# Cross-attention with a mixture of experts: a new order of the attention slots and another placement of the experts' operands

### What does this kernel compute?

```python
x = x + tanh(g_xattn) * attention(layernorm(x), ctx, mask)   # 16 heads of 32, rotary q and k
x = x + tanh(g_ffn) * experts(layernorm(x))
# attention: softmax(Q K^T / sqrt(32), masked) V, then W_o
# B, S, D = 8, 224, 512; the context has 750 rows of 512
# experts: 8, inner size 2048, float32
logits = xn @ gate_w.T;  affinity = softmax(logits)
gating, idx = top_k(affinity over S, 56)            # each expert picks 56 rows of each batch
h = silu(x_in @ w_gate.T) * (x_in @ w_up.T);  x_e = h @ w_down.T
out[b, idx] += gating * x_e
```

### What was edited?

It reorders the slots of attention, makes fewer pieces of the value products, asks for keys one pair of slots earlier, moves other loads and small steps to other slots, distributes the tiles that VectorE empties anew (15 a batch, 16 before), splits the first three weight units of the experts inside attention's end, takes the first gather's indices from PSUM directly, waits for each gathered part alone, and gives the buffers other places, so that the experts' streamed weights lie at the start of a 128-byte line and xs and h 64 bytes behind it.

```diff
+LINE = 32
+TOP_EDGE, MID_EDGE = 16, 16
...
-        c_hi = [sb(st, f"c_hi{j}", [P, DC, SK], F32R) for j in range(2)]
+        c_hi = [sb(st, f"c_hi{j}", [P, DC, SK + LINE // 2], F32R) for j in range(2)]   # c_lo too
...
-VPART = KC // (HG - 1)
+V_CHUNKS = {1: (0, KC), 7: (0, KC), 10: (0, 4), 11: (4, KC), 13: (0, 4), 15: (4, KC)}
-DVE_TILES = {0: (0, 1, 2), 1: (1,), 2: (1,), 6: (1, 2), 7: (0, 1), 8: (0,), 10: (2,), 11: (1,), 12: (1,), 13: (0,), 14: (0,), 15: (1,)}
+DVE_TILES = {0: (0,), 1: (0, 1), 2: (1,), 3: (1,), 4: (0, 1), 6: (1,), 8: (0,), 9: (1,), 11: (0, 1), 12: (0,), 14: (1,), 15: (0,)}
...
 # attention, SyncE
-                        if t + 6 < H:
-                            if not first or t + 6 >= KSLOTS:
-                                load_k(b, t + 6)
+                        if t + KSLOTS < H:
+                            load_k(b, t + KSLOTS)
...
 # attention, ScalarE
-                            if pc < QC:
-                                next_exp(pc)
+                            if pc == 0:
+                                for qc in range(QC):
+                                    next_exp(qc)
...
 # attention, TensorE: the body of a slot
                         turn_rows(b, t, 0)
-                        if t % HG:
-                            last_values()
+                        next_scores(0)
                         turn_rows(b, t, 1)
-                        next_scores(0)
                         next_scores(1)
                         turn_rows(b, t, 2)
...
+                        if t in V_CHUNKS:
+                            last_values()
...
 # end of attention, ScalarE
+                    for u in range(LEAD):
+                        act.wait_ge(first.w_in[u], 16)
+                        nc.scalar.activation(first.w_hi[u][:], first.w_raw[u][:], ACT.Copy).then_inc(first.whi_done, 1)
 # end of attention, VectorE
                     norm_2(b)
+                    low_w(0)
                     dve.wait_ge(rest_made, R_USES * b + R_XNT + 2)
                     nc.vector.tensor_copy(xT[:, 1], m_ps[1][:, 1, 0:2 * S]).then_inc(rest_free, 1)
+                    low_w(1)
+                    low_w(2)
                     logits(b)
...
 # experts, placement
-        h_hi = sb(st, "h_hi", [P, IC, SLOTS], F32R)
-        sb(st, "w_raw_place", [P, NRAW, UNIT])
-        w_hi = [sb(st, f"ws_hi{j}", [P, UNIT], F32R) for j in range(NRAW)]
+        sb(st, "first_place", [P, 3 * NRAW, UNIT])
+        w_raw, w_hi, w_lo = first.w_raw, first.w_hi, first.w_lo
+        sb(st, "half_line", [P, LINE // 2])
         xs_hi, xs_lo = sb(st, "xs_hi", [P, DC, SLOTS], F32R), sb(st, "xs_lo", [P, DC, SLOTS], F32R)
...
+        h_hi, h_lo = sb(st, "h_hi", [P, IC, SLOTS], F32R), sb(st, "h_lo", [P, IC, SLOTS], F32R)
...
 # experts, VectorE, before the first gather
+                nc.vector.tensor_copy(gather_i, gu_ps[0][0:RP, RG * E:2 * RG * E] ...).then_inc(gidx_done, 1)
...
-                for u in range(LEAD):
-                    split_w(0, u)
                 split_x(0)
...
 # experts, TensorE
-                    pe.wait_ge(gathered, 16 * RG * (e + 1))
-                    for c in range(DC):
-                        for g in range(RG):
+                    for g in range(RG):
+                        pe.wait_ge(gathered[g], 16 * (e + 1))
+                        for c in range(DC):
                             mm = nc.tensor.transpose(gu_ps[c][:, g * RP:g * RP + RP], xg[:, g, c * P:c * P + P], ident[0:RP, 0:RP])
...
-                    if u == 0:
-                        pe.wait_ge(xlo_done, DC * (e + 1))
...
+                            if u == 0 and k == 0:
+                                pe.wait_ge(xlo_done, DC * e + c + 1)
```

More of the change, by code:

```diff
@@ L70 @@
 F_XT, F_Q, F_USES = 0, 2, 4
+@dataclass
+class First:
+    w_raw: object
+    w_hi: object
+    w_lo: object
+    w_in: object
+    whi_done: object
+    wlo_done: object
 @dataclass
@@ L139, in program @@
         gains = sb(top, "gains", [P, 2])
-        w_in = [sem(f"w_in{j}") for j in range(NRAW)]
+        sb(top, "top_edge", [P, TOP_EDGE])
         with ExitStack() as mid:
@@ L151, in program @@
             with ExitStack() as late:
-                sb(late, "below", [P, IC * SLOTS - E_OVER * (KC // 2) * PAIR])
-                w_raw = [sb(late, f"w_raw{j}", [P, UNIT]) for j in range(NRAW)]
+                sb(late, "below", [P, FIRST - E_OVER * (KC // 2) * PAIR])
+                first = First(
+                    w_raw=[sb(late, f"w_raw{j}", [P, UNIT]) for j in range(NRAW)],
+                    w_hi=[sb(late, f"ws_hi{j}", [P, UNIT], F32R) for j in range(NRAW)],
+                    w_lo=[sb(late, f"ws_lo{j}", [P, UNIT], F32R) for j in range(NRAW)],
+                    w_in=[sem(f"w_in{j}") for j in range(NRAW)], whi_done=sem("whi_done"),
+                    wlo_done=[sem(f"wlo_done{j}") for j in range(NRAW)])
             ks = sb(mid, "ks", [3 * WAYS, KSLOTS, SK], F32R)
@@ L170, in program @@
                 v_stored=[sem(f"v_stored{k}") for k in range(KC // VT)])
+            sb(mid, "mid_edge", [P, MID_EDGE])
             project_context(nc, sem, sb, ps, both, ctxT, wk, wv, wq, x, maskq, gx, gf, consts, rotations, kd, vd, cst, gains)
             attend(nc, sem, sb, ps, both, x, maskq, wo, gatew, kd, vd, xn_rows, out, cst, ident,
-                   cos, sin, gains, gate_all, row_all, wstream, w_raw, w_in)
-        experts(nc, sem, sb, ps, w_raw, w_in, wstream, xn_rows, out_rows, cst, ident, gains, gate_all, row_all)
+                   cos, sin, gains, gate_all, row_all, wstream, first)
+        experts(nc, sem, sb, ps, first, wstream, xn_rows, out_rows, cst, ident, gains, gate_all, row_all)
 def project_context(nc, sem, sb, ps, both, ctxT, wk, wv, wq, x, maskq, gx, gf, consts, rotations, kd, vd, cst, gains):
@@ L183, in project_context @@
         w_lo = sb(st, "w_lo", [P, 2, DC, D], F32R)
+        c_hi = [sb(st, f"c_hi{j}", [P, DC, SK + LINE // 2], F32R) for j in range(2)]
+        c_lo = [sb(st, f"c_lo{j}", [P, DC, SK + LINE // 2], F32R) for j in range(2)]
         graw = sb(st, "graw", [P, 2])
@@ L605, in attend @@
 def attend(nc, sem, sb, ps, both, x, maskq, wo, gatew, kd, vd, xn_rows, out, cst, ident,
-           cos, sin, gains, gate_all, row_all, wstream, w_raw, w_in):
+           cos, sin, gains, gate_all, row_all, wstream, first):
     with ExitStack() as st:
@@ L617, in attend @@
         sm = sb(st, "sm", [QP, SR, QC, SK])
+        e_t = [sb(st, f"e_t{j}", [KP, KC // 2, PAIR]) for j in range(E_OVER, 2 * HG)] + both.e_t
         least, sums = sb(st, "least", [QP, KSLOTS, QC]), sb(st, "sums", [QP, 2, QC, HG])
         parts, spread = sb(st, "parts", [QP, 2, QC * HG]), sb(st, "spread", [QP, 2, QC, P])
-        e_t = [sb(st, f"e_t{j}", [KP, KC // 2, PAIR]) for j in range(E_OVER, 2 * HG)] + both.e_t
         c_r, cx = sb(st, "c_r", [P, S]), sb(st, "cx", [P, NG, S])
@@ L727, in body @@
                     for t in range(0, H, 2):
-                        if t + 6 < H:
-                            if not first or t + 6 >= KSLOTS:
-                                load_k(b, t + 6)
[L731 to L744, removed]
+                        if t == KSLOTS and first:
                             for k in range(KC // VT):
@@ L748, in body @@
                                 hold(k_stored[k], 16 * B * NG // 2)
-                        if t == 12 and not last:
-                            load_v(b + 1, 0)
+                        if t + KSLOTS < H:
+                            load_k(b, t + KSLOTS)
+                        elif not last:
+                            load_k(b + 1, t + KSLOTS - H)
+                        if t == 2 and not first:
+                            load_res(b - 1)
+                        if t == 4:
+                            load_v(b, 1)
+                        if not last:
+                            if t == 6:
+                                load_x(b + 2)
+                            if t == 8:
+                                load_mq(b + 1)
+                            if t == 14:
+                                load_v(b + 1, 0)
+                        if t == 10 and first:
+                            sp.dma_start(wo_sb[:], wo).then_inc(att_in, 16)
+                            sp.dma_start(gw_sb[:], gatew).then_inc(att_in, 16)
                 def end():
@@ L755, in end @@
                     for u in range(NRAW):
-                        sp.dma_start(w_raw[u][:], wstream[u]).then_inc(w_in[u], 16)
+                        sp.dma_start(first.w_raw[u][:], wstream[u]).then_inc(first.w_in[u], 16)
                     sp.wait_ge(x_in, 16 * (B + 1))
@@ L820, in body @@
                         if not last:
[L821 to L825, removed]
+                            if t in (2, 4):
+                                sines(b + 1, t // 2 - 1)
+                            if t == 6:
                                 stack_q(b + 1, 0)
                                 stack_q(b + 1, 1)
+                            if t == 10:
```

(62 more changed lines are left out.)

50 lines of the change are left out of this document (25 added, 25 removed).

### What did one profiled run look like?

One profiled execution on the slowest core, in us unless ns is written; L12 is line 12 of the kernel. 1 busy time (PEld: TensorE's weight loads), 2 busy tenths in 40 slices (PEclk: granted clock), 3 DMA queues, 4 the chain that ended last, 5 costly groups with the idle time before them and its releaser, 6 DMA issues.

```text
span 1834.4 us, 28481 instructions
## 1 busy us (share of the span) xinstructions
PE 1740.8 (95%) x10502; PEld 1545.1 (84%) x10502; DVE 1038.9 (57%) x1786; ACT 839.2 (46%) x1482; POOL 235.4 (13%) x302
## 2 busy tenths in 40 slices
PE   7999999899999999983999999999999999999995
PEld 6898998677777877753999999999999999999995
DVE  6666667777887787754544535435445354453541
ACT  3223225777776877742433434424344243343430
POOL 0000002131231232122000102002020020010101
PEclk9999999999999999995999999999999999999998
DMA  6544547756755755523333535335343252353421
GB/s 242 224 173 186 189 156 220 182 126 153 178 147 135 183 150 134 141 87 96 115 104 103 150 109 143 103 103 151 106 121 127 106 149 104 101 150 109 124 92 20
DMA packets 76301, 251.90 MB, mean 137 GB/s; under 512 B 10784, under 2 KB 10784, under 8 KB 74928
## 3 DMA queue, kind: packets, MB, share of 16 engines
q1 hardware_dynamic: 64208, 216.55, 38.3%
q0 software_dynamic: 12000, 34.12, 7.9%
HBM read 188.01 MB, written 51.61 MB: 131 GB/s over the span
## 4 chain that ended last, share of the span: by engine, by line
PE 52%; POOL 1%; DVE 0%; issue 0%; DMA 0%; DVEq 0%; ACT 0%; POOLq 0%
PE gu_ps L1624 11%; PE gu_ps L1623 11%; PE gu_ps L1622 11%; PE y_ps L1641 6%; PE y_ps L1640 6%; PE y_ps L1639 6%; PE y_ps L1650 1%; PE gu_ps L1608 1%; POOL out L1482 0%; DMA xg<-xn_rows,gather_i 0%; POOL gather_i L1469 0%; POOL xg L1472 0%; DVE xs_lo L1557 0%; DVE y_cols L1584 0%; PE gu_ps L1668 0%
## 5 line engine op out<-in xcount | busy, mean ns | idle before, releaser
L1622 PE MATMUL gu_ps<-xs_hi,ws_hi 128*128 128x448 f32 x1024 | 370.3, 362 | 3.0 <-DVE xs_lo L1557 3.0
L1624 PE MATMUL gu_ps<-xs_hi,ws_lo 128*128 128x448 f32 x1024 | 371.9, 363 | 0.0
L1623 PE MATMUL gu_ps<-xs_lo,ws_hi 128*128 128x448 f32 x1024 | 371.8, 363 | 0.0
L1552 DVE TENSOR_TENSOR ws_lo<-w_raw,ws_hi 128x1024 fp32r<-128x1024 f32 x192 | 235.2, 1226 | 189.3 <-ACT ws_hi L1502 188.3
L1502 ACT ACTIVATE ws_hi<-w_raw 128x1024 fp32r<-128x1024 f32 x192 | 201.5, 1051 | 163.7 <-PE y_ps L1641 150.6
L1298 PEld LDWEIGHTS t_ps<-cst,sm 112*125 112x125 f32 x1536 | 205.0, 190 | 68.6 <-issue 29.3
L990 DVE CUSTOM_DVE_ANT_0 sm<-m_ps,mq 112x752 f32<-112x752 f32 x256 | 229.7, 935 | 34.2 <-PE m_ps L1282 33.8
L1298 PE MATMUL t_ps<-cst,sm 112*125 112x112 f32 x1536 | 233.3, 281 | 15.0 <-DVE e_t L998 11.3
L880 ACT ACTIVATE sm<-sm,least 112x752 f32<-112x752 f32 x256 | 234.7, 919 | 13.7 <-DVE least L990 12.7
L1622 PEld LDWEIGHTS gu_ps<-xs_hi,ws_hi 128*128 128x128 f32 x1024 | 192.0, 187 | 16.9 <-issue 3.3
L1623 PEld LDWEIGHTS gu_ps<-xs_lo,ws_hi 128*128 128x128 f32 x1024 | 192.7, 188 | 14.6
(11 more groups left out here) (153 smaller groups left out, 2438.6 us busy)
## 6 DMA issues: line engine op xcount, KB each, us to landing
w_raw<-wstream SPq DMA_DIRECT2D x192, 512.0 KB, 3.5
ks<-k_split SPq DMA_DIRECT2D x192, 188.0 KB, 5.4
k_split<-k_split SPq DMA_DIRECT2D x32, 752.0 KB, 3.4
v_rows<-v_out SPq DMA_DIRECT2D x16, 750.0 KB
vs<-v_rows SPq DMA_DIRECT2D x16, 750.0 KB
c_raw<-ctxT SPq DMA_DIRECT2D x7, 1500.0 KB, 13.0
qs<-q_hi POOLq DMA_DIRECT2D x64, 112.0 KB, 5.1
mq_raw<-maskq SPq DMA_DIRECT2D x7, 656.2 KB, 10.9
```

The costliest lines, as they stand in the source:

```text
L1552: nc.vector.tensor_tensor(w_lo[s][:], w_raw[s][:], w_hi[s][:], ALU.subtract).then_inc(wlo_done[s], 1)
L1622: nc.tensor.matmul(o, w_hi[s][:, w], xs_hi[:, c], start=(c == 0), stop=False)
L1623: nc.tensor.matmul(o, w_hi[s][:, w], xs_lo[:, c], start=False, stop=False)
L1624: mm = nc.tensor.matmul(o, w_lo[s][:, w], xs_hi[:, c], start=False, stop=(c == DC - 1))
```

### What were the times without the change?

| what | value |
|---|---|
| median of 3 runs | 1837.83 us (1836.28 to 1838.93) |
| profiled execution, own time | 1836.25 us |
| its span | 1834.4 us |
| TensorE (PE) busy | 1740.8 us, 95% |
| VectorE (DVE) busy | 1038.9 us, 57% |
| ScalarE (ACT) busy | 839.2 us, 46% |
| GpSimd (POOL) busy | 235.4 us, 13% |
| PE busy, 300 to 800 us (attention) | 475.3 of 500 us |
| PE busy, 800 to 880 us (end of attention, top-k, first gather) | 45.3 of 80 us |
| PE busy, 1080 to 1400 us (experts) | 320.0 of 320 us |

### What was expected?

The prediction took TensorE to bound the kernel in both changed stages, attention and experts, with everything serial between them. Its terms summed as 1838 - 10 - 6 - 6 = 1816 us, with a range of 1802 to 1832.

### Faster or slower?

Run time went down by 2.6%.

The kernel after takes 1789.12 us (median of 4 runs, 1787.83 to 1791.95), the one before 1837.8 us: a ratio of 0.9738, 95% interval 0.9721 to 0.9755.

What follows compares the result with a forecast made beforehand.

Steps and rivals of the forecast that it cites:

- the term for attention: Attention: about half of TensorE's idle time ahead of transposes (15.0 us) and value products (7.8 us) comes back, -10 us.
- the order of turns and scores: Attention: one score group put into each gap between adjacent transpose groups covers the emptying of tiles; part of the -10 us.
- Experts: Down step: h_hi in the weights' half of a 128-byte line costs about 4.5 ns a matmul; 1536 matmuls give -6 us.
- Between the stages: Serial chain before the experts: index copy -3, row transposes -2.4, xs_lo wait -1.6, earlier weight splits some +1: -6 us.
- The wider rows of c_hi and c_lo in the projection: Projection: the new row pitch of c_hi and c_lo was counted as nothing.
- The stated way to a slower end: Attention: TensorE waits 0.2 us more for a tile in each of 128 slots, losing 26 us; kernel about 1842 us.

### Why was the prediction wrong?

The direction was right, and the sizes of two of the three terms. The kernel went from 1837.8 to 1789.1 us; 1816 was forecast, with a range of 1802 to 1832. The step that failed is the term for attention, in its size and in its cause.

**Attention: forecast -10 us, measured -39.5.** The prediction took the idle time listed ahead of TensorE's groups (about 25 us in all of attention) as all that there was to gain, and half of it as likely. Two things were hidden.

First, that list leaves out short waits: it shows none under 0.2 us, and it counts from the modelled end of a matmul. Of the eight batches, those from the third on are steady: each takes nearly the same time. In four steady batches of the kernel before the list shows 10.6 us, while the starts show that those batches took 4 times 5.3, or 21.2 us, longer than after. The Trainium skill (Perfetto Trace Analysis, "Summary: the profiler window per engine type") says that TensorE's reported end is an estimate; in this trace transposes that start 0.11 us apart are listed with a mean of 0.28 us, so a late start of less than the difference isn't seen.

Second, each piece of value products costs time around it. From the last transpose ahead of a piece to the next one behind it, a piece of 16 products takes 1.10 us and one of 48 takes 2.61, where two transposes in a row stand 0.11 apart: three short pieces put in 2.96 us, one long piece 2.50. A piece less saves some 0.23 us; with six pieces fewer that is 1.4 us a batch, and 11 us in eight batches. The Trainium skill (TensorEngine Tiling (Array Packing), "Key Properties") says that a change of tiling mode drains TensorE; the trace shows a cost at these changes, though not what TensorE does in it. Of the 5.3 us of a steady batch, listed waits are 2.65 and the pieces 1.4; the last 1.2 are, by subtraction alone, late starts too short to be listed.

**The cause: said to be the order of turns and scores.** A turn is the transpose of one tile of softmax rows. The prediction held that a score group in each gap between two turns covers the emptying of the tiles, and that TensorE bounds the stage. With this order alone the old kernel took 1843.8 us, 0.2% more than before, and its steady batches took 65.2 us, as before. The order did remove the waits where it was meant to (slot 8 went from 3.18 to 2.33 us, slot 12 from 3.00 to 2.65), but the time came back in slots 1, 10, 13 and 14, as waits for the mask step, the keys and other tiles. What was late was VectorE: in slot 8 of the old kernel it ran through q_lo, the residual and the normalising step before the tile that TensorE waited 0.73 us for, while it sat idle for 8.9 us in slots 3, 4, 6 and 15 of the same batch. So TensorE reached its next step sooner and waited there.

**The main cause of the 48.7 us** is that in attention the steps of VectorE and ScalarE, TensorE's slot and the key loads were fitted to each other, so that no wait of TensorE is listed in a steady batch: 65.3 us became 60.0, with VectorE busy 52 us in both. No single part that was tried makes the gain. Added one after the other to the old kernel (1837.8 to 1839.8 us): order 1843.8 us, pieces of values 1844.7, table of the tiles that VectorE empties 1836.6, earlier keys 1819.0, all the rest 1789.1. Taken away singly from the new one: the old table of tiles costs 44.3 us, values in thirds 24.6, both score groups together 8.8; these sum to more than the whole gain, so the parts depend on each other. The new table alone makes the old kernel 6.9 us slower, with TensorE's new slot it gives 8.1 us, and in the finished kernel 44. Of attention's 39.5 us, 20 come with order, pieces, table and earlier keys together (512.2 to 492.1 us from the first to the last softmax transpose); the other 19.5 come with the moved small steps, ScalarE's order and the other loads, which weren't tried apart, so which of them carries it stays open.

**The key loads: no term in the prediction.** In the old kernel no listed wait of a steady batch points at them. Once TensorE was faster, slot 1 waited for them, and asking for them earlier, with the next values' load behind them, gave 17.6 us (1836.6 to 1819.0).

**Experts: forecast -6 us, measured -4.5.** The size was about right. Down matmuls started 204.06 ns apart before and 200.43 after, which times 1536 is 5.6 us. (The prediction's 4.5 ns are a misreading: its rows have 367 and 363 ns, and 4 times 1536 gives its 6 us.) Some 0.9 us were lost again at the start of the experts: there matmuls start 0.37 us apart, at the lower of TensorE's two clock levels (granted 0.50 in the stretch just before), from 860.5 to 863.8 us in the old kernel, and from 816.6 to 821.8 in the new one. The reason given, that h_hi lay in the same half of a 128-byte line as the weights, is supported but not shown. With xs moved into the weights' half of a line, gate and up matmuls went from 200.2 to 202.9 ns and the kernel took 8.0 us more (one run), so such a placement does cost time. But h was never moved alone, and in the old kernel the down matmuls on h_lo, which stood in the other half, were as long as those on h_hi (367 and 366 to 367 ns).

**Between the stages: forecast -6 us, measured -5.3.** From TensorE's transpose of the gates and indices to the first expert matmul, 19.4 us became 12.5; the stretch ahead of it, which now holds the first split of weights, grew by 1.6 us. The GpSimd copy of 3.36 us left the chain of waits, the row transposes behind the gather went from 3.23 to 1.77 us (eight are left in the chain, where four were forecast) and the low parts of the gathered rows (xs_lo) from 2.23 to 0.64. The forecast had -7 and +1.

**The wider rows of c_hi and c_lo in the projection: forecast nothing, measured +0.9 us** up to the first softmax transpose; the key matmuls started 172.3 ns apart before and 173.5 after. The two buffers also changed their place, so it may be either.

**The stated way to a slower end**, TensorE waiting longer for its tiles in the new order, did not happen. With the order alone, the waits for tiles in four steady batches fell from 7.2 to 4.5 us; the kernel took 4.8 us more all the same, since its first two batches took 6.0 us more (and one later batch 2) in the profiled run; why, stays open. Even with the old table of tiles in the new kernel, where these waits were 10.0 us, the kernel took 1833.4 us and was no slower than the old one.

### What carries over to other kernels?

Where several engines pass small tiles to each other with one or two buffers between them, look at when each engine reaches the tile that the next one waits for, slot by slot, and not at its busy share. Such a schedule may have to be changed as a whole: here parts that cost 9 to 44 us when taken from the finished kernel gave nothing, or a loss, when the order or the table was put alone into the old one, or the pieces with the order, so that a trial of one part said little about it. Size what is to be gained from the starts of the instructions, comparing like slots, and take the listed idle time for less than the whole, as it was here (10.6 of 21.2 us in four batches).

### What did the runs show of the hardware?

- With xs put into the weights' 64-byte half of a 128-byte line, gate and up matmuls (448 columns) started 202.9 ns apart, for 200.2. The down matmuls went from 204.1 to 200.4 ns when weights, xs and h were all placed anew. Why a line's half matters, and whether it is the whole reason for the down matmuls, no run here shows.
- Splitting a group of four score matmuls in two, with transposes between, costs TensorE nothing: three turns and two score groups take 1.97 us from start to start in either order. Going over to value products with 32-column weights and back costs some 0.23 us a time.
- With TensorE's new slot and table in the old kernel, key loads issued right behind a 750 KB load took up to 16.7 us to land, where the median of all key loads was 5.6 us. Before the scores waited for them, nothing in the wait lists of the old kernel's steady batches pointed at them.
